# Plan of the last layer's gated branch: later products with values, wider norm steps, a later gated network and a longer pass

### Which function is being tuned?

```python
def _layer(x, wqkv, qs, ksc, wo, lg, lb, w1, b1, w2, b2):
    h = shift_token(x)
    q, k, v = jnp.split(h @ wqkv, 3, axis=-1)          # 8 heads of 64
    q, k = rotary_xpos(l2norm(q) * qs, l2norm(k) * ksc)
    o = local_attention(q, k, v)                        # windows of 64, each sees itself and the last one
    x = x + o @ wo
    h = shift_token(x)
    h = (h - mean(h)) / jnp.sqrt(var(h) + 1e-05) * lg + lb
    a, g = jnp.split(h @ w1 + b1, 2, axis=-1)
    return x + (a * jax.nn.gelu(g, approximate=False)) @ w2 + b2
```

### What does the change do?

Only the planned times of `Ffn3` differ. The products with values and the copies of their results get a distance of their own behind the scores, `WEIGH_AFTER3`. The pace of the blocks, the norm steps, the start of the gated network and the length of a pass are set anew. By these formulas a pass is planned at 130.6 units before and at 136.3 after.

```diff
-MAKE_PACE3, WINDOW_PACE3, TURN_AFTER3 = 7.5, 6.5, 8.0
+MAKE_PACE3, WINDOW_PACE3, TURN_AFTER3, WEIGH_AFTER3 = 7.8, 6.5, 8.0, 11.6
 MAKE3 = [2.0 + MAKE_PACE3 * t for t in range(BLOCKS)]
 ROOT3 = MAKE3[-1] + 6.5
 SCALE3 = [ROOT3 + 2.6 + 2.1 * t for t in range(BLOCKS)]
 TURN3 = [SCALE3[0] + 2.4 + 2.5 * t for t in range(BLOCKS)]
 SCORE3 = [TURN3[1] + 3.0 + WINDOW_PACE3 * m for m in range(WINDOWS3)]
-OUT3 = SCORE3[-1] + TURN_AFTER3 + 4.6
-NORM3 = [OUT3 + 6.4 + t for t in (0.0, 1.3, 2.1, 2.8, 3.9, 5.6, 5.9, 8.0, 8.8)]
-GATE3 = NORM3[-1] + 1.0
+OUT3 = SCORE3[-1] + WEIGH_AFTER3 + 2.2
+NORM3 = [OUT3 + 6.4 + t for t in (0.0, 1.3, 2.4, 4.4, 5.4, 6.4, 7.6, 8.8, 9.8)]
+GATE3 = NORM3[-1] + 2.6
 MLP3 = GATE3 + 9.8
-PASS3 = MLP3 + 5.0
+PASS3 = MLP3 + 6.0
 UPDATE3 = PASS3 + 0.2
...
     def pe_products(self, s, r, start):
         for m in range(WINDOWS3):
-            now = start + SCORE3[m] + TURN_AFTER3 + 2.4
+            now = start + SCORE3[m] + WEIGH_AFTER3
             yield now
...
     def act_products(self, s, r, start):
         for m in range(WINDOWS3):
-            yield start + SCORE3[m] + TURN_AFTER3 + 3.5
+            yield start + SCORE3[m] + WEIGH_AFTER3 + 1.1
             self.act_keep(s, r, m)
```

### What does the profiler show before the change?

One profiled execution on the slowest core, in us unless ns is written; L12 is line 12 of the kernel. 1 busy time (PEld: TensorE's weight loads), 2 busy tenths in 40 slices (PEclk: granted clock), 3 DMA queues, 4 the chain that ended last, 5 costly groups with the idle time before them and its releaser, 6 DMA issues.

```text
span 3906.2 us, 43056 instructions
## 1 busy us (share of the span) xinstructions
PE 3027.4 (78%) x15912; PEld 1384.5 (35%) x16002; DVE 2560.6 (66%) x2915; ACT 2032.3 (52%) x3628; POOL 1557.2 (40%) x938
## 2 busy tenths in 40 slices
PE   4899989755678777777767798766778888888876
PEld 2233333412223222223224524211335555554544
DVE  4888724399987888888883243877446565565553
ACT  1566641344567676676662213676345556555544
POOL 2221101134566666766672011444234444344432
PEclk7899989766788888777878798888789998998998
DMA  3222100211111221121120002001000000000000
GB/s 87 46 43 41 26 2 0 79 38 26 36 37 32 48 45 37 37 50 40 27 47 11 1 0 77 22 22 27 6 10 20 20 11 20 10 20 20 10 16 26
DMA packets 79742, 114.48 MB, mean 29 GB/s; under 512 B 16270, under 2 KB 49422, under 8 KB 78106
## 3 DMA queue, kind: packets, MB, share of 16 engines
q1 hardware_dynamic: 68268, 103.06, 11.0%
q0 software_dynamic: 11264, 8.66, 1.6%
HBM read 37.70 MB, written 17.33 MB: 14 GB/s over the span
## 4 chain that ended last, share of the span: by engine, by line
PE 48%; DVE 22%; ACT 15%; issue 7%; POOL 3%; DMA 2%; SPq 1%; POOLq 0%; DVEq 0%; ACTq 0%
DVE layer_mamba_state L1348 8%; DVE psum L1336 4%; PE psum L1120 3%; PE psum L2468 3%; ACT layer_mamba_decay L1274 3%; PE psum L2499 3%; PE psum L1197 3%; PE psum L783 2%; PE psum L236 2%; PE psum L2162 2%; PE psum L248 2%; PE psum L242 2%; PE psum L913 2%; PE psum L2552 2%; ACT L1274 2%
## 5 line engine op out<-in xcount | busy, mean ns | idle before, releaser
L1377 POOL TENSOR_TENSOR layer_mamba_state<-layer_mamba_state,layer_mamba_c 128x1024 f32<-128x1024 f32 x320 | 781.2, 2450 | 593.2 <-DVE layer_mamba_state L1348 588.6
L1348 DVE TENSOR_TENSOR_SCAN layer_mamba_state<-layer_mamba_decay,psum 128x1024 f32<-128x1024 f32 x320 | 731.5, 2286 | 44.4 <-ACT layer_mamba_decay L1274 12.0
L1197 PE MATMUL psum<-layer_mamba_state,two_to_one 128*64 128x512 f32 x1280 | 440.1, 780 | 127.7 <-DVE layer_mamba_x L1365 82.2
L1274 ACT ACTIVATE layer_mamba_decay<-layer_mamba_delta_wide,layer_weights 128x511 f32<-128x511 f32 x640 | 415.8, 711 | 77.6 <-DMA layer_mamba_delta_wide<-layer_mamba_delta 42.3
L1336 DVE TENSOR_TENSOR psum<-psum,layer_mamba_u_wide 128x1024 f32<-128x1024 f32 x320 | 393.3, 1229 | 65.4 <-PE psum L1155 27.5
L724 DVE TENSOR_REDUCE layer_peak<-psum 128x2 f32<-128x1024 f32 x256 | 308.6, 1221 | 95.0 <-PE psum L695 90.2
L796 ACT ACTIVATE layer_exps<-psum 128x1024 f32<-128x1024 f32 x256 | 256.0, 1023 | 149.8 <-PE psum L763 149.7
L2865 POOL TENSOR_TENSOR layer_p<-layer_p,layer_stats 128x512 f32<-128x512 f32 x128 | 133.2, 1041 | 297.8 <-DVE layer_stats L2788 297.7
L2659 ACT ACTIVATE layer_p<-psum,layer_stats 128x128 f32<-128x128 f32 x512 | 181.5, 369 | 128.4 <-DVE layer_stats L2781 128.0
L2852 POOL TENSOR_TENSOR layer_qk<-layer_qk,layer_v_between 128x1024 f32<-128x1024 f32 x64 | 150.5, 2351 | 218.2 <-DVE layer_v_between L2752 216.4
L1155 PE MATMUL psum<-layer_mamba_bc,layer_mamba_pick 96*64 96x512 bf16 x768 | 165.0, 457 | 87.0 <-DVE psum L1336 63.3
(11 more groups left out here) (349 smaller groups left out, 6072.9 us busy)
## 6 DMA issues: line engine op xcount, KB each, us to landing
layer_mamba_delta_wide<-layer_mamba_delta SPq DMA_DIRECT2D x160, 128.0 KB, 2.4
layer_mamba_u_wide<-layer_mamba_work SPq DMA_DIRECT2D x160, 128.0 KB, 2.4
layer_v_between<-layer_v SPq DMA_DIRECT2D x16, 512.0 KB, 4.3
qk_dram<-layer_qk_parts SPq DMA_DIRECT2D x16, 384.0 KB, 2.9
layer_q_rows<-qk_dram SPq DMA_DIRECT2D x96, 64.0 KB
layer_k_rows<-qk_dram SPq DMA_DIRECT2D x96, 64.0 KB
layer_v_between<-layer_v SPq DMA_DIRECT2D x16, 384.0 KB, 5.6
layer_weights<-weights_dram SPq DMA_DIRECT2D x1, 4147.0 KB, 14.2
```

What stands on the lines that cost most here:

```text
L1197: e = pe.matmul(c.psum[j * HALF:(j + 1) * HALF, self.sum_banks[h], :], c.two_to_one[:, :], self.state[i % len(self.state)][:, j, :], start ...
L1274: e = act.activation(decay[:, j, 1:SEQ], self.delta_wide[h][:, j, 1:SEQ], ACT.Exp, scale=rates[:, rate:rate + 1])
L1348: dve.tensor_tensor_scan(state, decay, self.fill.rearrange("p j t -> p (j t)"), 0.0, ALU.mult, ALU.add).then_inc(self.scanned, 1)
L1377: pool.tensor_tensor(state, state, self.both(self.c_wide[turn % self.C_BUFFERS][:, :]), ALU.mult).then_inc(self.multiplied, 1)
```

### What were the times without the change?

| what | before |
|---|---|
| time, median of 3 | 3910.06 us (3905.43 to 3916.63) |
| time of the profiled execution | 3907.57 us |
| span of the profiled execution | 3906.2 us |
| TensorE busy | 3027.4 us, 78% |
| VectorE busy | 2560.6 us, 66% |
| ScalarE busy | 2032.3 us, 52% |
| GpSimd busy | 1557.2 us, 40% |
| mean granted TensorE clock | 0.854 of full speed |

### Did it help?

Run time went down by 0.54%.

The changed kernel takes 3889.78 us (median of 5, 3888.40 to 3899.34), the kernel before, over its five executions, 3913.93 us: 24 us less. The ratio is 0.9946 with a 95% interval of 0.9928 to 0.9964. The profiled execution took 3888.40 us, its span is 3887.0 us; in the table it stands beside that of before.

A forecast was written before the change was run, and what follows sets the result against it. TensorE was taken to set the pace in the last gated network. About 70 us of waits removed less 25 us given back made 45 us net off 3910 us: 3865 us predicted, range 3825 to 3910.

The forecast's parts named there:

- TensorE sets the pace, and an instruction placed too close behind its input stops it.: Last gated network: TensorE, busy 514.7 of 600 us, takes instructions in written order and waits while other slots' work stands ready.
- 60% of the four waits' 116.8 us are removed, about 70 us.: TensorE's waits at products with values (45.5 + 17.5 us), norm's column sums (26.1) and gated network's start (27.7): 60% removed.
- 1.2 units more covers most waits of the products.: Products with values stand 3.6 units behind the turning instead of 2.4, covering most of their waits, mean near 1.1 us.
- 25 us are given back.: Shifted orders between slots bring 25 us of waits back elsewhere: turned queries, normed weights, activation tables.
- The new interleaving loads VectorE and ScalarE together and costs more than it gains: Head rotation and other slots' scores coincide; each pass loses 2 us net, about 3940 us; slower by over 0.3%: chance 0.13.

### Why was the prediction wrong: the waits moved, and the clock brought the gain?

The forecast was 3865 us, 45 us less; measured was 24 us less, 3889.78 against 3913.93 us. The direction was right, the size was about twice too large.

The main cause of the measured gain is TensorE's clock. Before, TensorE waited twice in each norm, some 1.7 us for the squares and again for the norm's result, each behind a wait of 0.78 us for a copy. Behind the pair the granted clock was at its lower level in three norms out of four (0.51 and 0.50 in the windows read), and the products for queries and keys, which take 1.99 us, took 3.41 us. In the changed kernel other slots' work stands ahead of both places. Half-clock time in the stage fell from 192 to 115 us; TensorE was busy in 167 us of it before and in 89 us after. Half of the difference, 77 or 79 us, is an estimate of the time won, some 39 us, and the stage less its waits is 39.7 us shorter (872.8 to 833.1 us). The waits themselves grew by 14.4 us, and the difference is the 25.3 us of the stage. The clock's part is shown by a run as well: the kernel before, with its order kept and 48 useless products put into just these two waits, took 3880.89 us, 34 us less with 51.3 us of work more, at 103 us of half clock.

What removed the two waits is the new stand of the slots against each other, not the wider distances: with the longer pass alone, norm steps and gated network as before, they fell from 53.8 to 3.0 us just as in the changed kernel. That run took 4011.14 us, as TensorE then waited 29.3 us for the inverse of the norm's root and 52.1 us for the gated network's hidden values, where the changed kernel waits 2.6 and 3.8 us. The wider norm steps and the later gated network matter there: with the old ones in the changed kernel these two waits are 15.2 and 35.9 us.

What each part of the plan brings next to the others is shown by putting parts back with the pass held at 136.3 units. With the old norm steps and the old start of the gated network the kernel took 3938.35 us, 49 us above the changed one. With the old distance of the products it took 3885.34 us, no different within the intervals. With the old pace of the blocks it took 3859.03 us: next to the others this part of the change costs 31 us. The parts do not simply add up.

Point by point:

- "TensorE sets the pace, and an instruction placed too close behind its input stops it." Right: in both kernels no other engine is busier in the stage, and TensorE's waits are for results of others.
- "60% of the four waits' 116.8 us are removed, about 70 us." The size is nearly right: they fell to 52.5 us, 64.3 us less. The reason is not, for 50.8 us of it are the norm's two waits, which go with the longer pass at the old distances too; that the size fits is luck.
- "1.2 units more covers most waits of the products." Wrong. These waits fell from 63.0 to 49.5 us, and a product stood right behind the turning 53 times instead of 56. A planned distance shortens a wait only if another instruction lands in it. The norm's two waits made up for it by going almost wholly.
- "25 us are given back." This is the step that failed. The other waits grew by 78.7 us (40.6 to 119.3 us). The largest, 1.8 to 32.4 us, is ahead of the norm's means: before, a block of heads and values stood there (3 us), and after, it stands behind them, where it covers the wait for the squares. That wait was moved more than removed (26.1 to 1.4 us). The longer pass alone moves it in the same way (30.6 us ahead of the means).
- The clock was missing from the sum, put at nothing without a reason. By waits alone the change would have been 14 us slower; the 39 us from the clock made it faster. That the total came near half of the forecast is two errors that partly cancel.
- "The new interleaving loads VectorE and ScalarE together and costs more than it gains", the way to slower, did not happen in the changed kernel (38 table loads ahead of exponentials, 39 before). Something like it happened in two runs: the longer pass alone, and the changed kernel with the old norm steps and start of the gated network, both had 50 such loads and were slower than before.

The Trainium skill's page "TensorE: Matmul & The Clock Gate" describes, under "A second HAM failure mode: psum-queue depth-cycling", a bf16 kernel whose throughput suffers because short idle spells between groups of matmuls make the clock oscillate. The trace agrees for these fp32 products: in the norm read before the change no wait is above 1.92 us, and the clock falls twice in it. The page "ScalarE: Activation LUTs" puts a table load at about 1283 ns in "What ACT_TABLE_LOAD costs", and the rows here have a mean of 1283 ns.

Open is why the wider pace of the blocks brings waits of 1.56 us where the old pace has 0.37 us, beyond the fact that the score step and the heads blocks change places there; no run moved that pair alone. In the norm read with the old steps put back, one extra table load of 1.28 us and a window's exponentials stand between the Gelu and the root that VectorE waits for; what the extra loads alone cost was not tried.

### What carries over to other kernels?

Count a short wait of TensorE at more than its length when another stands close before it: look at the granted clock behind it and at the same instruction's duration elsewhere, and price both. A planned distance is worth what comes to stand in it, so compare the order of instructions before and after, not the plan's numbers, and look for the waits that the new order makes. With several interleaved slots take each part of such a plan back by itself: here the time rose by 49 us without one part, did not change beyond the noise without another, and fell by 31 us without a third.

### What did the runs show of the hardware?

Filling waits with useless matrix products made the kernel before 34 us faster, although TensorE's work grew by 51.3 us.

The length of one wait does not tell whether it costs clock. In the kernel before, most falls stood behind a wait of 0.78 us followed by one of 1.76 or 1.92 us, with 0.69 us of work between. A wait of 2.41 us ahead of the norm's means, longer than either, was followed by a fall in only 4 of the 12 places of the changed kernel that had it; filling it changed neither the stage's half-clock time (115 us) nor the time (3894.79 us against 3889.78 us, intervals overlapping).
